# Residual sum of the feed-forward jobs: one VectorE pass, or a ScalarE pass and a GpSimd pass

**Trace summary.** One profiled execution on the slowest core, in us unless ns is written; L12 is line 12 of the kernel. 1 busy time (PEld: TensorE's weight loads), 2 busy tenths in 40 slices (PEclk: granted clock), 3 DMA queues, 4 the chain that ended last, 5 costly groups with the idle time before them and its releaser, 6 DMA issues.

```text
span 148.8 us, 3010 instructions
## 1 busy us (share of the span) xinstructions
PE 142.0 (95%) x945; PEld 126.0 (85%) x945; DVE 126.3 (85%) x437; ACT 128.6 (86%) x255; POOL 96.8 (65%) x142
## 2 busy tenths in 40 slices
PE   7699999999999999999999999999899999999990
PEld 7489898889889889897988988889789898979790
DVE  2796378689699999999989999999999999564674
ACT  3277898989999998979999999799798997979862
POOL 1438225887798937994899899979963954450200
PEclk9999999999999999999999999999999999999998
DMA  4984000000000000000000000010020010120222
GB/s 133 269 219 138 4 2 0 0 0 7 0 0 0 4 4 0 0 0 0 4 0 2 0 0 4 2 55 15 0 73 4 13 58 26 49 68 3 70 70 71
DMA packets 10510, 5.09 MB, mean 34 GB/s; under 512 B 1152, under 2 KB 10496, under 8 KB 10496
## 3 DMA queue, kind: packets, MB, share of 16 engines
q1 hardware_dynamic: 9808, 4.53, 10.6%
q10 hardware_dynamic: 688, 0.39, 0.9%
HBM read 2.82 MB, written 2.10 MB: 33 GB/s over the span
## 4 chain that ended last, share of the span: by engine, by line
PE 68%; DVE 14%; ACT 8%; issue 4%; DMA 3%; POOL 2%; ACTq 0%; DVEq 0%
PE work L1000 28%; PE hidden L921 8%; PE hidden L925 8%; PE hidden L922 7%; PE work L934 3%; DMA fc_raw<-in_L_ffn_W_fc_dram 3%; ACT signs L517 2%; PE att_work L1031 2%; PE att_value L1055 2%; ACT square L494 2%; DVE stats_att L599 2%; PE att_work L921 2%; PE att_work L922 2%; PE att_work L925 2%; DVE weight_sum L763 2%
## 5 line engine op out<-in xcount | busy, mean ns | idle before, releaser
L1000 PE MATMUL work<-proj_t,square 128*128 128x128 f32 x480 | 61.7, 276 | 0.1
L1000 PEld LDWEIGHTS work<-proj_t,square 128*128 128x128 f32 x480 | 59.1, 192 | 2.9 <-POOL square L422 0.5
L517 ACT ACTIVATE signs<-work 128x512 uint8<-128x512 f32 x73 | 41.3, 619 | 5.3 <-PE work L1000 5.3
L489 ACT ACTIVATE relu<-hidden 128x512 f32<-128x512 f32 x64 | 38.0, 626 | 0.0
L494 ACT ACTIVATE square<-relu 128x512 f32<-128x512 f32 x53 | 35.5, 670 | 0.3
L921 PE MATMUL hidden<-in_hi,fc_lo 128*128 128x512 f32 (+1 forms) x66 | 27.5, 417 | 0.1
L925 PE MATMUL hidden<-in_lo,fc_hi 128*128 128x512 f32 (+1 forms) x66 | 25.6, 388 | 0.0
L922 PE MATMUL hidden<-in_hi,fc_hi 128*128 128x512 f32 (+1 forms) x66 | 25.5, 386 | 0.0
L401 POOL TENSOR_TENSOR rstd<-var_eps,minus_half 128x4 f32<-128x4 f32 x15 | 15.3, 1023 | 15.0 <-DVE neg_mean L612 15.0
L407 POOL TENSOR_SCALAR normed_att<-x_att,neg_mean_att,rstd_att 128x128 f32<-128x128 f32 x32 | 18.3, 585 | 0.8
L672 DVE TENSOR_TENSOR in_lo<-work,in_hi 128x512 fp32r<-128x512 f32 x15 | 10.2, 678 | 9.1 <-ACT in_hi L485 9.0
(11 more groups left out here) (117 smaller groups left out, 250.9 us busy)
## 6 DMA issues: line engine op xcount, KB each, us to landing
x_first<-_attn_hidden_states_dram SPq DMA_DIRECT2D x7, 256.0 KB, 3.8
out_dram<-x_out SPq DMA_DIRECT2D x7, 256.0 KB, 2.2
out_dram<-x_out SPq DMA_DIRECT2D x4, 64.0 KB, 1.5
x_first<-_attn_hidden_states_dram ACTq DMA_DIRECT2D x1, 128.0 KB, 2.7
x_first<-_attn_hidden_states_dram SPq DMA_DIRECT2D x1, 128.0 KB, 2.5
fc_raw<-in_L_ffn_W_fc_dram SPq DMA_DIRECT2D x1, 128.0 KB, 2.7
fc_raw<-in_L_ffn_W_fc_dram ACTq DMA_DIRECT2D x1, 128.0 KB, 4.0
proj_raw<-in_L_ffn_W_proj_dram SPq DMA_DIRECT2D x1, 128.0 KB, 3.2
```

What stands on the lines that cost most here:

```text
L489: nc.scalar.activation(relu[j.lane][:, c, :], bank_of_hidden(j, c)[:], ACT.Relu).then_inc(relu_made[j.lane], 1)
L517: nc.scalar.activation(signs[j.lane][:, k, :], work[j.lane][:], func, bias=bias, scale=scale).then_inc(signs_made[j.lane], 1)
L1000: last = nc.tensor.matmul(work[j.lane][:, tokens], square[j.lane][:, c, tokens], proj_t[:, c, :], start=(c == 0 and t == 0), stop=(c == NC ...
```

**Timings so far.**

- time: 150.43 us, median of 2 runs (150.07 and 150.79)
- profiled execution: 150.79 us, of which the profile's span is 148.8 us
- PE busy: 142.0 us, 95% of the span
- PEld busy: 126.0 us, 85%
- ACT busy: 128.6 us, 86%
- DVE busy: 126.3 us, 85%
- POOL busy: 96.8 us, 65%
- chain of work that ended last: PE 68%, DVE 14%, ACT 8%, issue 4%, DMA 3%, POOL 2%
- the residual sum on DVE: x_att 8 times, median 690 ns; x_out 7 times, median 694 ns

**Reference program.**

```
def _L0_ffn_ref(x, W_fc, W_proj):
    h = jnp.square(jax.nn.relu(jnp.einsum('bsd,fd->bsf', x, W_fc)))
    y = jnp.einsum('bsf,df->bsd', h, W_proj)
    def step(mem, _):
        reset = spike_fn(mem - THRESHOLD)
        mem_new = BETA * mem + y - reset * THRESHOLD
        return (mem_new, spike_fn(mem_new - THRESHOLD))
    _, spks = jax.lax.scan(step, zeros_like(y), None, length=5)
    return jnp.sum(spks, axis=0) / 5

def _L0_attn_ref(h, ...):            # after a layer norm
    keys, values = h @ Wk.T + bk, h @ Wv.T + bv
    w = jnp.exp((keys @ Wka.T + bka) / sqrt(d))
    w = w / jnp.cumsum(w, axis=1)
    return jnp.cumsum(w * keys, axis=1) * values

x = x + 0.5 * _L0_ffn_ref(_layernorm(x), W_fc, W_proj)
x = x + _L0_attn_ref(_layernorm(x), ...)
x = x + 0.5 * _L0_ffn_ref(_layernorm(x), W_fc, W_proj)
```

**Change tried.** For every job but the last, ScalarE writes 0.1 * count as floats to a new buffer `counted` (one for each of two lanes), and GpSimd adds x to it. VectorE's pass is gone. On ScalarE the new instruction stands in step i for job i - 2, behind `weight`. On GpSimd the new instruction stands in step i for job i - 1, between `ff_normalise` and `att_normalise`, and the squares move from the end of a step to its start.

```
+        counted = [sb(f"counted{l}", [P, S]) for l in LANES]
...
     GpSimd
+            def ff_add(j):
+                if j.is_last:
+                    return
+                pool.wait_ge(counted_made[j.lane], j.turn + 1)
+                nc.gpsimd.tensor_tensor(flat(x_of[NEXT[j.layer]][j.batch]), counted[j.lane][:],
+                                        flat(x_of[j.layer][j.batch]),
+                                        ALU.add).then_inc(x_made[NEXT[j.layer]], 1)
+
             for i in range(FIRST_STEP, STEPS):
+                for j in feed_forward(i):
+                    ff_squares(j)
                 for j in feed_forward(i + 2):
                     ff_normalise(j)
+                for j in feed_forward(i - 1):
+                    ff_add(j)
                 for b in attention(i + 2):
                     att_normalise(b)
                 for b in attention(i + 1):
                     att_guess_sum(b)
                     att_guess_share(b)
-                for j in feed_forward(i):
-                    ff_squares(j)
...
     ScalarE
+            def ff_counted(j):
+                if j.is_last:
+                    return
+                wait_sums(act, j, j.sign_adds)
+                for last in feed_forward(j.index - 2):
+                    act.wait_ge(x_made[NEXT[last.layer]], last.batch + 1)
+                nc.scalar.activation(counted[j.lane][:], sign_sum[j.lane][:], ACT.Copy,
+                                     scale=RESIDUAL_STEP).then_inc(counted_made[j.lane], 1)
...
                 for b in attention(i):
                     att_weight(b)
+                for j in feed_forward(i - 2):
+                    ff_counted(j)
                 for j in feed_forward(i):
                     ff_square(j, 1)
                     ff_relu(j, 2)
...
     VectorE
-            def ff_add(j):
-                if j.is_last:
-                    return
-
-                wait_sums(dve, j, j.sign_adds)
-                nc.vector.scalar_tensor_tensor(
-                    flat(x_of[NEXT[j.layer]][j.batch]), sign_sum[j.lane][:], RESIDUAL_STEP,
-                    flat(x_of[j.layer][j.batch]), ALU.mult, ALU.add).then_inc(x_made[NEXT[j.layer]], 1)
...
-                for j in feed_forward(i - 2):
-                    ff_add(j)
```

More of the change, by code:

```diff
@@ L308, in macaron_kernel @@
         sign_sum_made, pool_sum_made = sems("sign_sum_made", LANES), sems("pool_sum_made", LANES)
+        counted_made = sems("counted_made", LANES)
         x_made = sems("x_made", ("att", "second", "out"))
```

**Predicted.** The prediction took PE to bound the kernel over the span, with ScalarE and GpSimd almost without a gap in attention steps. It summed 150.4 + 7 + 2 + 2.7 + 2 + 1.5 to about 165.5 us and predicted 165 us, 158 to 171.

**Outcome.** New time over old: 1.192, so slower.

The changed kernel took 181.28 us (median of 11 runs, 178.18 to 182.94) where the kernel before took 150.51 us (median of 10, 150.07 to 152.39): ratio 1.192, 95% interval 1.186 to 1.197, so 19% slower. The profiled execution of the changed kernel took 178.89 us, with a span of 177.1 us against 148.8 us; the one before took 150.79 us.

The account below looks back on a forecast made before the run.

Parts of the forecast that it names:

- the sign: Whole kernel: predicted slower, with chances of 0.96 slower, 0.03 same and 0.01 faster.
- the attention statistics of batches 0 to 2: VectorE's statistics wait for the same step's sum, about 3 us later; slack takes about half, 2 us added beyond the loop.
- The loop of the attention steps: Attention steps, weight through count pass and GpSimd's add to ScalarE's off-square: 1.3 us later each, some seven steps, 7 us.
- The squares of jobs 14 and 15: GpSimd's squares stand behind a waiting add, PE's contraction follows: 2 us for job 14, 2.7 us for job 15.
- The end: Job 14's count pass behind the last signs, then add and a 256 KB store: kernel ends 1.5 us later.
- VectorE's relief: 0.69 us a job, 10.4 us in all, taken from VectorE, which isn't the limit; much of it worth nothing.
- GpSimd's adds: The new GpSimd pass of each job, priced as the guess_sum multiply: 1.27 us.

**Why the prediction had the sign right and the size wrong.**

The prediction was 165 us, 158 to 171; the kernel took 181.28 us. It had the direction and most of the path; one term was sized at a fraction of what it cost. Differences here are between profiled executions, 178.89 us for the changed kernel and 150.79 us before. Steps are those of the software pipeline; the sum of job 0, the first of the 16 feed-forward jobs, stands in step 2.

**The term that failed: the attention statistics of batches 0 to 2.** The prediction saw that VectorE's statistics wait for a sum of the same step that now ends 3 us later, wrote "slack takes about half", and added 2 us in all beyond its loop. Steps 2 to 4, in which these three sums and statistics stand, came out 12.6 us longer. With the sums of these three jobs alone put back on VectorE the kernel took 169.77 us (profiled 167.82 us, 11.1 us less), and those steps were as long as in the kernel before. This is the largest single part of the loss. With VectorE making all the sums and the two new passes still running into a spare buffer, 4.4 of the 12.6 us were left, so 8.2 us of them come from the readers of the late sum. The mistake has two halves.

- *It is a closed path, not a delay with slack.* VectorE's weight_key (the product of weight and key), its in_lo (the low part of PE's next input) and PE's transposes stand behind the statistics in strict order; ScalarE's relus and weight, and so the next count pass, hang on them. VectorE stood idle for 2.15, 6.30 and 5.81 us before the three statistics. With PE's idle time filled by matmuls that nobody reads, at a clock of 1.00, the kernel still lost 8.9 us in these steps, of which about 4.5 us are the readers' wait. The prediction priced lateness once; it had to follow the late sum to the next late sum.
- *PE's clock halved behind three idle times.* Behind idle times of 1.1, 2.7 and 3.1 us PE's granted clock fell to 0.50, from 2.4 to 1.2 GHz, for some 3 us, just while it ran the expansions (its matmuls with W_fc) on the path; PE's busy time in the three steps was 5.1 us longer for the same matmuls. Filling matmuls in the idle time kept the clock at 1.00, made these steps 3.8 us shorter and brought the kernel to 175.97 us (profiled 175.83, 3.1 us less). The prediction had no term for it. The Trainium skill, "TensorE: Matmul & The Clock Gate", section "HAM oscillation — how this bites in real kernels", describes a matmul loop whose DMA waits of about 3 to 5 us make each next tile start at half the clock. The traces here agree in the pattern and not in the size: the three idle times were shorter, and the measured rows decide.

**The loop of the attention steps: 7 us forecast.** The prediction followed the count pass, GpSimd's add, its layer norm, guess_sum and ScalarE's off-square (its pass over guess_sum) into the next step, got 1.3 us and gave seven such steps 7 us, though seven times 1.3 is 9.1. In step 8 the path from the end of weight to the end of the off-square took 7.2 us, as forecast. Steps 5 to 11, with six of the eight attention steps, lost 6.9 us, 0.5 to 1.4 in each, and the step without attention lost 1.1 us as well. That the total agrees is partly luck. Moving the count pass on ScalarE ahead of the relus left 2.7 us in these steps with the same instructions, and the kernel took 166.42 us; so 4.2 of the 6.9 us hang on where the pass stands. But with GpSimd not waiting for ScalarE at all, and VectorE making the sums too, 4.7 us were left. How that divides into ScalarE's 0.52 us for each pass, GpSimd's load, VectorE's own passes and the contention told of below is not settled.

**The squares of jobs 14 and 15: 2 and 2.7 us forecast.** PE waited for GpSimd's square, which stood behind an add that waited for ScalarE; the steps lost 2.85 and 2.71 us. With the two squares put ahead of the adds these steps lost 1.5 us together instead of 5.6, and the kernel took 173.57 us (profiled 5.7 us less), though a part of that gain was the clock in other steps.

**The end: 1.5 us forecast, 2.9 measured.** The count pass of job 14 stands behind the last signs, as forecast. The forecast let the kernel end with that job's store of 256 KB. But the last job's four stores of 64 KB stand behind it in SyncE's program: it was issued at 173.13 us and the four from 173.55 to 175.06 us, one after another, so the last was issued 6.2 us after the last job's signs began, against 3.4 us before. VectorE's last sum of 128x128, beside GpSimd's add of job 14, took 1.31 us instead of 0.28; it ended at 173.25 us, so it cost little here. With VectorE making the sums and the new passes writing a spare buffer it took 1.28 us, and the end was 1.0 us longer than before.

**VectorE's relief was worth little, as said, and was smaller than said.** 10.4 us of passes went away, but busy time fell by 2.6 us only, because other passes were stretched beside GpSimd's longer work: the 42 sign sums took 386 ns on average in place of 306. No run takes the relief alone; with all the passes back on VectorE the kernel was 10.1 us faster. GpSimd's adds were priced at 1.27 us and took 1.26 to 2.28 us, 1.53 on average.

The split of the 28.1 us, by taking causes away one after another: 10.1 us are waits of the readers of the sum (178.89 to 168.83 us, with VectorE making the sums and the new passes still running), the clock's share among them; 9.6 us are GpSimd's waits for ScalarE (168.83 to 159.25 us); 8.5 us are left for the load of both passes. This last is an upper bound, since VectorE's own 10.4 us of passes ran in that kernel too. The shares belong to this order of taking away.

**What to carry to other kernels.**

Before an operation is moved to another engine, list who reads its result in the same pipeline step and what stands behind that reader in its in-order program; if the path comes back to the moved operation, each turn pays the lateness, and slack counts once. Freed time on an engine that is held by that very wait is worth nothing. Where the bounding engine gets idle times of 1 to 3 us, as here, look at its granted clock behind them as well, and try the place of the new pass first: here order alone gave back 13.2 of 28.1 us.

**What the hardware showed that I had not expected.**

*GpSimd and VectorE hold each other.* A GpSimd add of 128x512 took 1.27 us alone and 2.28 us when VectorE's scan with two SBUF inputs had started 0.02 us ahead. Timeline of the changed kernel:

```profile
107.08 1.21 DVE L777 TENSOR_TENSOR_SCAN weight_sum<-ones,weight 128x512 f32<-128x512 f32 x1
107.10 2.28 POOL L459 TENSOR_TENSOR x_att<-counted,x_first 128x512 f32<-128x512 f32 x1 [0.71 <-ACT counted L538]
```

The scan ended at 108.29 and the add 1.09 us later. The other way round, VectorE's 0.28 us pass took 1.31 us behind a GpSimd add at the end of the kernel. The Trainium skill, "SBUF — State Buffer", section "Who interferes with whom", says that a VectorE instruction with two SBUF inputs and a GpSimd instruction that reads SBUF contend for one shared port, and that the one that comes second waits for the first to finish. By that rule, both cases agree. So a pass on GpSimd is not only slower, it can also add up to its own length to VectorE's two-input passes beside it.

*The clock fell behind short idle times, and not behind all of them.* In the changed kernel it fell behind three idle times of 1.1, 2.7 and 3.1 us. Behind those of 2.90 and 3.19 us before the contractions of jobs 14 and 15 it stayed at 1.00. With the sums of jobs 0 to 2 back on VectorE, the same wait in step 14, 2.89 us long, was followed by a clock of 0.50. With only the two squares moved, so that the first steps were the same, the clock stayed at 1.00 in steps 2 and 3 and fell only in step 4. So the length of an idle time alone doesn't say whether the clock falls; what decides it is open.
